# Attention: order of the max-row transfers and head loads on SyncE, one load for k, and maxima in two bfloat16 parts

## The diff under test

SyncE now issues, in the step of head n, the max rows of head n + 2, and after them the loads of head n + 4; the max rows of heads 0 and 1 are issued ahead of the loop. k is stored in DRAM as five parts per head (0, 1, 2, 0, 1), so that a single transfer with overlapping source rows loads its three groups of 24 rows, where three transfers did. The maxima are split into two bfloat16 parts, not three: two GpSimd operations and two row transfers in place of four and three. The third row of the q tile stays at the zeros of its first memset.

```diff
-LOADS = 2 + PARTS
+LOADS = 3
+MAX_PARTS = 2
+STORED = ((0, 1, 2), (0, 1, 2, 0, 1))
...
-        mp = sb("mp", [NKT, RING, PARTS, P], BF16)
+        mp = sb("mp", [NKT, RING, MAX_PARTS, P], BF16)
...
-        kp = nc.dram_tensor("k_parts", [HEADS, PARTS * DH, N], BF16).ap()
+        kp = nc.dram_tensor("k_parts", [HEADS, len(STORED[1]) * DH, N], BF16).ap()
...
-                    d = dst[b * H:(b + 1) * H, :, c0:c0 + BLK].rearrange("h (a d) t -> a h d t", a=PARTS)
-                    for a in range(PARTS):
-                        sp.dma_start(d[a], parts[:, w, a, :]).then_inc(s.parts_out[w], 16)
+                    d = dst[b * H:(b + 1) * H, :, c0:c0 + BLK].rearrange("h (a d) t -> a h d t", d=DH)
+                    for place, a in enumerate(STORED[w]):
+                        sp.dma_start(d[place], parts[:, w, a, :]).then_inc(s.parts_out[w], 16)
...
-                k_src = [kp[bass.ds(n, 1), a * DH:(a + 1) * DH, :].rearrange("o p t -> (o p) t")
-                         for a in range(PARTS)]
+                k_one = kp[bass.ds(n, 1), 0:PARTS * DH, :].rearrange("o p t -> (o p) t")
+                k_src = bass.AP(k_one.tensor, k_one.offset, [[DH * N, PARTS], [N, PARTS * DH], [1, N]])
...
-                for a in range(PARTS):
-                    sp.dma_start(ks[a * 24:(a + 1) * 24, slot, :],
-                                 bcast(k_src[a], 0, PARTS)).then_inc(s.qk_in[slot], 16)
+                sp.dma_start(ks[0:KQ, slot, :], k_src).then_inc(s.qk_in[slot], 16)
...
                 sp.wait_ge(s.msplit, n + 1)
-                for a in range(PARTS):
+                for a in range(MAX_PARTS):
...
-                if type(i) is not int or n + 1 < HEADS:
-                    max_rows(n + 1, (r + 1) % RING)
+                if type(i) is not int or n + 2 < HEADS:
+                    max_rows(n + 2, (r + 2) % RING)
...
             max_rows(0, 0)
+            max_rows(1, 1)
             rounds(engine_loop(sp), step)
...
-                            act.wait_ge(s.parts_out[w], 16 * PARTS * j)
+                            act.wait_ge(s.parts_out[w], 16 * len(STORED[w]) * j)
...
-                link(v.tensor_tensor(mrest[:], mf[:, par, :], mp[:, slot, 0, :], ALU.subtract))
-                link(v.tensor_tensor(mp[:, slot, 1, :], mrest[:], nil[:], ALU.add))
-                v.tensor_tensor(mp[:, slot, 2, :], mrest[:], mp[:, slot, 1, :], ALU.subtract).then_inc(s.msplit, 1)
+                v.tensor_tensor(mp[:, slot, 1, :], mf[:, par, :], mp[:, slot, 0, :],
+                                ALU.subtract).then_inc(s.msplit, 1)
```

More of the change, by code:

```diff
@@ L345, in build @@
         mf = sb("mf", [NKT, 2, P])
-        mrest, nil = sb("mrest", [NKT, P]), sb("nil", [NKT, P])
-        mp = sb("mp", [NKT, RING, PARTS, P], BF16)
+        nil = sb("nil", [NKT, P])
+        mp = sb("mp", [NKT, RING, MAX_PARTS, P], BF16)
         rec = sb("rec", [P, 2, NKT // 2])
@@ L389, in sp_attention @@
                     sp.wait_ge(s.parts_ready, 2 * j + w + 1)
-                    d = dst[b * H:(b + 1) * H, :, c0:c0 + BLK].rearrange("h (a d) t -> a h d t", a=PARTS)
-                    for a in range(PARTS):
-                        sp.dma_start(d[a], parts[:, w, a, :]).then_inc(s.parts_out[w], 16)
+                    d = dst[b * H:(b + 1) * H, :, c0:c0 + BLK].rearrange("h (a d) t -> a h d t", d=DH)
+                    for place, a in enumerate(STORED[w]):
+                        sp.dma_start(d[place], parts[:, w, a, :]).then_inc(s.parts_out[w], 16)
             for w in range(2):
-                sp.wait_ge(s.parts_out[w], 16 * NB * PARTS)
+                sp.wait_ge(s.parts_out[w], 16 * NB * len(STORED[w]))
             def load(n, slot):
                 q_src = qp[bass.ds(n, 1), :, :].rearrange("o p t -> (o p) t")
-                k_src = [kp[bass.ds(n, 1), a * DH:(a + 1) * DH, :].rearrange("o p t -> (o p) t")
-                         for a in range(PARTS)]
+                k_one = kp[bass.ds(n, 1), 0:PARTS * DH, :].rearrange("o p t -> (o p) t")
+                k_src = bass.AP(k_one.tensor, k_one.offset, [[DH * N, PARTS], [N, PARTS * DH], [1, N]])
                 v_src = vall[:, bass.ds(n, 1), :, :].rearrange("p o k d -> p (o k d)")
                 sp.dma_start(qs[0:KQ, slot, :], bcast(q_src, 0, PARTS)).then_inc(s.qk_in[slot], 16)
-                for a in range(PARTS):
-                    sp.dma_start(ks[a * 24:(a + 1) * 24, slot, :],
-                                 bcast(k_src[a], 0, PARTS)).then_inc(s.qk_in[slot], 16)
+                sp.dma_start(ks[0:KQ, slot, :], k_src).then_inc(s.qk_in[slot], 16)
                 sp.dma_start(vr[:, slot, 0:NKT * VW], v_src).then_inc(s.qk_in[slot], 16)
@@ L839, in scores @@
                 if kt == 0:
-                    pe.wait_ge(s.m_in[slot], 16 * PARTS * (i * (ROUND // RING) + r // RING + 1))
+                    pe.wait_ge(s.m_in[slot], 16 * MAX_PARTS * (i * (ROUND // RING) + r // RING + 1))
                 if type(i) is not int or n or kt >= 2:
@@ L986, in pool_attention @@
             split_max(0, 0, 0)
-            rounds(lambda count: st.loop(count, 3 * ROUND), step)
+            rounds(lambda count: st.loop(count, ROUND), step)
         @block.gpsimd
```

## The program it belongs to

```python
# attn0 (full attention, rotary positions, scale 1/sqrt(128))
q, k, v = rope(split(x @ Wq + bq)), rope(split(x @ Wk + bk)), split(x @ Wv + bv)
scores = jnp.einsum('bhnd,bhmd->bhnm', q, k) / jnp.sqrt(jnp.float32(d))
weights = jax.nn.softmax(scores, axis=-1)
inter = jnp.einsum('bhnm,bhmd->bhnd', weights, v)
return inter.transpose(0, 2, 1, 3).reshape(b, n, d) @ Wo + bo

# attn1 (causal, q from x @ W_dq @ W_uq, k and v from x @ W_dkv, scale 1/sqrt(8))
scores = jnp.where(causal, jnp.einsum('bqhd,bkhd->bhqk', Q, K) / math.sqrt(D_K), -jnp.inf)
out = jnp.einsum('bhqk,bkhd->bqhd', jax.nn.softmax(scores, axis=-1), V)
```

## Where the time went without the edit

| what | value |
|---|---|
| time, median of 3 | 2896.26 us |
| the profiled execution's own time | 2892.65 us |
| its span in the trace | 2890.8 us |
| busy over the span: PE, DVE, ACT, POOL | 77%, 60%, 46%, 28% |
| 2000 to 2600 us (inside attn1's heads): PE, DVE, ACT busy | 551.03, 414.10, 312.78 of 600 us |
| the same stretch: transposes of maxima (one a head) | 57 |
| 550 to 650 us (inside attn0's heads): PE, DVE busy | 98.57, 92.01 of 100 us |
| granted clock in these two stretches | 0.99 and 1.00 |
| GpSimd's first split operation, mean of 128 | 448 ns |
| k loads over both stages | 384 of 48.0 KB |
| stores of k parts over both stages | 48 of 128.0 KB |

### Its profile

How to read it: one execution, slowest core, us unless ns; L and a number is a source line. 1 busy time by engine, 2 the same in 40 slices (tenths; PEclk the granted TensorE clock), 3 DMA queues, 4 the chain that set the end, 5 groups by cost and what they waited for, 6 DMA issues and landing times.

```text
span 2890.8 us, 79605 instructions
## 1 busy us (share of the span) xinstructions
PE 2213.3 (77%) x30216; PEld 1374.0 (48%) x30216; DVE 1730.5 (60%) x3840; ACT 1326.5 (46%) x2260; POOL 805.8 (28%) x1108
## 2 busy tenths in 40 slices
PE   1778168998998999965882387369989899995773
PEld 0667023443443444444772286135555555553663
DVE  6200777997998999964006700657667677776302
ACT  2433233776776777753332322225545455553321
POOL 0577200111111111104773177001111111110574
PEclk8899587999999999987996599659999999997797
DMA  3455221010100000113553122330111111111224
GB/s 92 144 166 158 65 77 37 31 31 29 31 31 27 31 31 31 30 31 107 168 170 87 50 74 73 81 91 31 35 33 36 32 36 36 38 33 45 53 80 116
DMA packets 148655, 186.17 MB, mean 64 GB/s; under 512 B 40480, under 2 KB 106944, under 8 KB 148160
## 3 DMA queue, kind: packets, MB, share of 16 engines
q1 hardware_dynamic: 129856, 143.41, 16.5%
q0 software_dynamic: 18432, 37.79, 4.9%
HBM read 133.66 MB, written 41.94 MB: 61 GB/s over the span
## 4 chain that ended last, share of the span: by engine, by line
PE 40%; DVE 16%; POOL 13%; SPq 12%; issue 8%; DMA 8%; ACT 1%; POOLq 0%; DVEq 0%; ACTq 0%
PE ps L796 19%; PE ps L870 9%; POOL results L939 7%; POOL work L930 6%; SPq L405 5%; DMA qs<-mp 4%; SPq L413 3%; PE ps L713 3%; PE ps L725 3%; DVE rowmax L1319 3%; DMA work<-tokens_in,token_of 2%; SPq L403 2%; DVE sums L1039 1%; SPq L407 1%; DVE xnT L1162 1%
## 5 line engine op out<-in xcount | busy, mean ns | idle before, releaser
L1319 DVE TENSOR_REDUCE rowmax<-ps 128x1 f32<-128x512 f32 (+3 forms) x1792 | 1066.2, 632 | 244.3 <-PE ps L796 241.4
L620 ACT ACTIVATE work<-ps 128x1024 f32<-128x1024 f32 (+7 forms) x1024 | 856.0, 838 | 624.8 <-PE ps L796 612.4
L796 PE MATMUL ps<-ks,qs 96*32 96x512 bf16 (+3 forms) x7168 | 770.9, 369 | 36.5 <-DMA vr<-vall 15.1
L796 PE MATMUL ps<-qs,ks 128*32 128x512 bf16 (+3 forms) x7168 | 662.0, 360 | 59.4 <-DMA qs<-mp 44.9
L870 PE MATMUL ps<-work,vr 128*32 128x256 f32 (+1 forms) x6656 | 644.1, 376 | 3.8 <-issue 3.5
L976 POOL TENSOR_TENSOR mp<-mf,nil 8x128 bf16<-8x128 f32 x128 | 57.3, 448 | 1434.5 <-DVE mf L1334 1434.5
L796 PEld LDWEIGHTS ps<-ks,qs 96*32 96x32 bf16 x7168 | 234.1, 94 | 381.9 <-DVE rowmax L1319 305.4
L930 POOL DMA_INDIRECT work<-tokens_in,token_of x288 | 279.6, 971 | 416.4 <-DVE token_of L1182 329.6
L796 PE MATMUL ps<-cbf 128*32 128x128 bf16 x4096 | 356.4, 222 | 0.2 <-issue 0.2
L796 PEld LDWEIGHTS ps<-qs,ks 128*32 128x32 bf16 x7168 | 250.8, 97 | 169.7 <-issue 77.0
L939 POOL DMA_INDIRECT results<-work,row_of x288 | 281.4, 977 | 95.3 <-issue 83.8
(11 more groups left out here) (175 smaller groups left out, 1667.1 us busy)
## 6 DMA issues: line engine op xcount, KB each, us to landing
wts<-in_experts SPq DMA_DIRECT2D x80, 578.0 KB, 3.9
qs<-q_parts SPq DMA_DIRECT2D x128, 144.0 KB
ks<-k_parts SPq DMA_DIRECT2D x384, 48.0 KB
work<-results SPq DMA_DIRECT2D x64, 256.0 KB, 5.1
tokens_in<-xn SPq DMA_DIRECT2D x8, 1024.0 KB, 5.1
wts<-in_experts SPq DMA_DIRECT2D x16, 512.0 KB, 4.1
q_parts<-parts SPq DMA_DIRECT2D x48, 128.0 KB, 2.3
k_parts<-parts SPq DMA_DIRECT2D x48, 128.0 KB, 2.3
```

Source lines behind the costliest of these rows:

```text
L620: nc.scalar.activation(ws[:, kt, lo:N], st[:, lo:N], ACT.Exp, scale=s.scale).then_inc(s.exp_done, 1)
L796: mm = nc.tensor.matmul(ps[own, bank, c0:c1], weights[:, own], moving, start=start, stop=stop, skip_group_check=True)
L1319: return v.tensor_reduce(rowmax[:, slot, c // BLK, q:q + 1], ps[:, bank, 0:w], AX.X, ALU.max)
```

## Forecast, written ahead of the run

The prediction took attn1's heads to be bounded by a 9.8 us loop just above TensorE's 9.6 us; -30 us heads, +15 us stores and -5 us attention starts gave -20 us, so 2876 us, range 2854 to 2900.

## Measured

Change in run time: +3.6%.

The changed kernel takes 2998.86 us (median of 4 runs, 2995.6 to 3007.63) against 2896.35 us before: ratio 1.0362, 95% interval 1.0338 to 1.0386, so 3.6% slower. The profiled execution has a span of 2993.8 us, 103.0 us more than before.

The account below looks back on a forecast made before the run.

Parts of the forecast that it names:

- The loop: attn1's heads: first maxima through transpose, GpSimd's split, SyncE's issues and the loads' landing, together 9.8 us against TensorE's 9.6 us.
- a gain of 41: Attention heads: lifting the max rows from behind five loads could give back 41 us over 64 heads; 30 us was counted.
- The term that failed most: Last part of the 9.8 us turn in attn1's heads: up to 3.66 us from v's issue to its landing.
- TensorE's wait for the max rows: attn1's heads: 36.2 us idle over 57 heads, 0.64 us a head, which the change was to remove.
- The strongest way to the other side: Heads: loads land later, the turn becomes 10.5 us or more, the gain vanishes, stores remain, about 2908 us; slower had chance 0.11.
- Two stores more a block: Projections: two more issues of 0.6 us in the k store chain, 1.25 us a block, costing 15 us in all.
- The 9 us for attn1: attn1's projections: seven blocks pay the two added store issues in full, 9 us.
- the 6 us for attn0: attn0's projections: the added stores cost about 6 us, as VectorE is nearly full there.
- the 5 us at the starts of the attentions: Start of each attention: two k issues, one row transfer and two splits saved, 5 us in all.
- In attn0's heads nothing was expected: attn0's heads: TensorE is busy 98.57 of 100 us, hiding SyncE's work, so almost no gain was claimed.

## Review

### Why the prediction was wrong

Forecast were 2876 us (2854 to 2900), 0.7% faster; measured were 2998.86 us, 3.6% slower.

**The main cause of the outcome.** The kernel's two attention stages, attn0 and attn1, first make and store q and k (the projections) and then go head by head. The max rows of a head are its row maxima, which TensorE transposes, VectorE fetches, GpSimd splits and SyncE moves into the q tile. In the changed order SyncE issues the loads of head n + 4 only after the max rows of head n + 2, and so after the split of maxima whose transpose stands, in TensorE's order, behind the first maxima of the same step, which wait for the load issued a turn earlier. That closes a loop through TensorE, VectorE, GpSimd, SyncE and the DMA engines of about 12 us a head in attn1, longer than the 10.5 us that a head took. With the old order alone put back, the changed kernel took 2875.68 us in place of 2998.86; with the new order alone put into the kernel before, that took 3167.97 us (one run).

**The loop was seen and mis-sized.** The prediction laid it out and summed it to 9.8 us, next to 9.6 us of TensorE's work (551 us over 57 heads are 9.7), and took 11 us off a gain of 41 for it. The chain of the changed kernel gives 12.35 us for the turn that starts at 2404.52 us and 11.95 in the mean of 44 turns. The term that failed most is the last, 3.66 us from the issue of v to its landing, which measured 5.05 in that turn and 4.99 in the mean. It was read at the start of attn1, where three k issues stretched over 2.25 us ahead of it, and was added to a k issue of 0.8 us. But the load of q and k is not bound by issues: a 144 KB load with a source of three groups of 24 rows runs on three DMA engines, q and k on the same three, so that each engine moves 48 packets of 84 ns one behind another, 4.03 us. From the issue of q to the landing of v it took 6.90 us with three k transfers (at the start of attn1, before) and 6.97 us with one (2409.90 to 2416.87, after), where the sum had 0.85 + 0.8 + 3.66 = 5.31:

```profile
1932.55 0.89 SPq L403
...
1935.79 3.66 DMA vr<-vall
```

The saved issues came back in the landing. When q and k were loaded as 72 plain rows each, over twelve engines, in the new order, the step fell to 9.65 us; the issues got shorter in that run too, by about 1 us a head, against 3.8 us for the whole load (one run). On the number of engines the Trainium skill states (DMA: Bandwidth & Descriptors, Rules for kernel authors) that an outermost dimension of c, such as a broadcast of c copies, confines the whole transfer to at most c engines. The packet records agree: 3 packets of 4 bytes, read as one completion write for each engine, stand behind such a load and 12 behind one of 72 rows, and three and twelve packets of 2 KB are in flight at a time.

**The rest of the excess in the loop**, in the same turn of 12.35 us, is 0.66 us from the first maxima to the transpose (1.91 us against 1.25; 1.64 in the mean), and 0.56 us of gaps between SyncE's issues (3.61 us from the first row transfer to v's issue, for which the sum had 3.05).

**The clock was not in the sum, and it is the smaller part.** TensorE's busy time between 2000 and 2600 us came to 505.5 us for about 49 heads, 10.3 us a head, where before it was 9.7. The granted clock in that stretch was 0.93 after and 0.99 before. The turn that starts at 2404.52 us ran at 0.86, partly at 1.2 GHz in place of 2.4:

```profile
2393.00:2405.00 12.00, 9.77 (x216) 6.49 (x219) 7.23 (x16) 5.47 (x9) 0.86 (x2) 1.00 0.09 31
2405.00:2417.00 12.00, 10.73 (x195) 6.49 (x188) 7.23 (x16) 5.46 (x9) 0.87 (x2) 0.86 0.10 31
2417.00:2428.60 11.60, 9.60 (x211) 6.18 (x211) 7.24 (x16) 5.46 (x9) 0.87 (x2) 1.00 0.10 32
2598.00:2699.00 101.00, 85.19 (x1827) 53.42 (x1819) 65.00 (x144) 48.93 (x81) 7.79 (x18) 1.00 0.10 32
```

These are three turns of the changed kernel and nine steps near the end of attn1 (window, its length, busy time of PE, PEld, DVE, ACT, POOL, then the granted clock, DMA share, GB/s). In the slow turn the ten matmuls ahead of the transpose took 1.20 us, in the next turn nine took 0.61. But those nine steps near the end, all at 1.00, still took 11.0 to 11.7 us, and the eight steps between 2000 and 2580 us that ran at 1.00 took 11.4 to 12.0: the loop is longer than the old step at the full clock too. TensorE had stood idle before each turn; that the idle time is what lowered the clock was not tried by itself, and the nine steps near the end had nearly as much of it (1.8 us each, against 1.9).

**What was right.** TensorE's wait for the max rows, 36.2 us of 600, is gone in the changed kernel. With the old order put back it was 10.9 us, so most of it went with the other two parts of the change. The strongest way to the other side was named, loads landing later and a loop above 10.5 us, but priced at 2908 us, as if the loop could only eat the gain; over the 63 steps of the stage the mean rose from 10.4 to 11.9 us, and the stretch by 94.6 us. Two stores more a block were forecast at 15 us for both stages; the projections grew by 9.6 and 9.7 us, 19 in all. The 9 us for attn1 held, the 6 us for attn0, where VectorE was thought to hide a part, were too few. Of the 5 us at the starts of the attentions 1.3 us can be found: from the first load to the first row transfer attn0 took 22.1 us before and 21.8 after, attn1 18.5 and 17.5. In attn0's heads nothing was expected; 6.9 us came back there. That is not the new order's doing: with the old order put back 6.0 us came back too, and TensorE's wait for max rows there, 6.1 us before between 500 and 1300 us, was gone as well.

**What the other parts are worth.** With the old order, k's single load and the two-part maxima together bring 26.5 us in attn1's heads (670.8 to 644.3) and 6 us in attn0's, pay 19 us for the stores, and end 0.7% below the kernel before. That this kernel's 2875.68 us are the 2876 us of the forecast is luck: the forecast expected the gain from the new order, which this kernel doesn't have. Which of the two parts brings how much was not separated.

### What to carry to other kernels

When an in-order queue gets a new order, follow each wait in it around to itself: work that waited for nothing but a free buffer may come to wait for the result of its own predecessor, and then the whole turn, landing included, is a floor under the step. Size a load by the DMA engines that its outermost dimension lets it use and by what stands in front of it on those engines, not by its issues; merging transfers that share the same few engines saves issue time, and here it brought the landing no nearer. A sum that comes within a few per cent of the other bound is a coin toss, and its range has to hold the side where the loop wins by microseconds a step.

### What was not expected of the hardware

- Loads with three groups of rows as the outermost dimension used three DMA engines, q and k the same three: 48 packets of 84 ns on each, 4.03 us for 288 KB, while the DMA share of the stretch was 0.10. One k transfer in place of three left the time from the issue of q to v's last packet at 6.48 us (6.45 before).
- A small transfer on the same queue shares that line: with the old order and one k transfer, 2 KB of max rows took 4.06 us to land behind a k load, and 1.67 to 2.35 us in the kernel before, where the k issues were spread out.
- A load of 72 plain rows was issued in 0.31 us in the middle of 60 (single ones of k took up to 1.61), one of three groups of 24 rows in 0.80 us.
- Between 2000 and 2600 us, where TensorE stood idle for 1.9 us of each step, its granted clock was 0.93; over nine steps near the end of attn1 it stood idle for 1.8 us of each and the clock was 1.00.
